# GpSimd's gather program written out flat, its row numbers read from where they are made, in a graph network on one core

## The chip, the core and the metric

The kernel runs on one core of a Trainium2 chip. The core has five engines that work through lists of instructions of their own and wait for each other by semaphores: TensorE (PE, matrix products), VectorE (DVE), ScalarE (ACT), GpSimd (POOL), and SyncE (SP), which here only issues transfers. The metric is the device time of one execution in microseconds (us). Before the change it is 2609.44 us, the median of three runs (2608.43 to 2609.91).

## What is computed

The reference has two layers over a graph with 50,000 nodes and 25,000 edges, whose rows have 128 floats. Cut to what matters:

```python
# layer A: three SAGE convolutions, then x + h, then a layer norm
mean = segment_sum(x[src], dst) / max(count, 1)        # 25,000 rows gathered by src
h = mean @ Wl.T + bl + x @ Wr.T                         # relu after the first and the second
x = layernorm(x + h3)
# layer B: attention over the edges, grouped by src, then a layer norm
q, k, v = (x @ Wq)[src], (x @ Wk)[dst], (x @ Wv)[dst]
attn = softmax over the edges of one src of (einsum(q, k + edges @ Wek) * scale) @ W_exp
out = (v_nodes - segment_sum(attn * (v + edges @ Wev), src)) @ W_out
x = layernorm(x + out)
```

## The kernel before, in words

The edges are sorted on the core first (DVE and PE, the first 160 us). From then on the kernel works in chunks of 512 edges (49 chunks, `NC`) or 512 nodes (98 chunks), each chunk as four tiles of 128 rows (`TPC`), in these stages:

- **mean0, mean1, mean2**: the three mean passes over the edge chunks. POOL gathers the 512 rows of a chunk with four indirect transfers into one of eight slots of `GX` (`gather`, L656 to L659); PE transposes them (L869), DVE sums segments with a scan and scales, SP stores the result. mean0 gathers rows of the input `x` by sorted src. While it runs, PE and DVE also look up, for each edge, in which row the neighbours' mean will stand; the places go to `lookup`. mean1 and mean2 gather from the tables that the passes before stored, by `lookup`. Beside mean1 and mean2, PE, ACT and DVE run all 98 node chunks through the three layers ("dense").
- **dst**: for the nodes that receive edges, POOL gathers rows of `x` (4 transfers a chunk), PE, ACT and DVE compute the full row, and POOL scatters it into `x_prime` with 4 more (`put`, L700 to L715; `settle`, L717, hands the slot back once they have landed).
- **attend**: POOL gathers the edge's own row, the src row and the dst row of each edge: 12 transfers a chunk. PE, ACT and DVE do the attention and, beside it, the output of all nodes.
- **rest**: SP loads the rows of nodes with edges again and POOL scatters them into the output, 4 transfers a chunk.

Every engine has its order of work written out by hand. `run` (L111) takes stages with a lead (how many steps ahead of the loop's step a stage works), writes the first and the last steps out, and puts the steps between in a loop on the engine itself, eight chunks to one turn of the loop. In such a loop the chunk's number is a register, so a transfer can't name the column of row numbers directly. POOL therefore copies the row numbers of a block of four chunks (`BLOCK`) out of the tables `col_i` and `lookup` into small tiles with fixed places (`idx_a` to `idx_d`, L643 to L650) one step ahead of the block's first gather; one copy a block in the mean passes and in rest, two in dst, three in attend. A block's copy in a mean pass waits until PE has transposed chunk c+3-8 (`mean_stage`, L664), so that all four places of its tile are free; in mean1 it also waits for the looked-up places of the whole block. Each gather then waits for its copy (`idx_ready`) and until its own slot of `GX` is free.

Of the kernel before, what the change touches and what calls it, by code (L numbers as in the profile page):

```python
# [6 lines left out]
I32 = mybir.dt.int32  # L7
# [4 lines left out]
P = 128  # L12
TPC = 4
CH = P * TPC
U = 8
BLOCK = 4
MARKS = 8
MARK_TILES = 200
LAG = 6
# [120 lines left out]
def take_cols(ap, start, n):  # L140
    return ap[:, start:start + n] if isinstance(start, int) else ap[:, bass.ds(start, n)]
# [6 lines left out]
def gnn_kernel(nc, x, src, dst, ea, Wl0, bl0, Wr0, Wl1, bl1, Wr1, Wl2, bl2, Wr2,  # L148
# [5 lines left out]
    NC = -(-E // CH)  # L154
# [21 lines left out]
    with ExitStack() as ctx:  # L176
        def sb(name, shape, dt=F32):
            return ctx.enter_context(nc.sbuf_tensor(name, shape, dt))

        def sem(name):  # L180
            return ctx.enter_context(nc.semaphore(name))
# [51 lines left out]
        col_i = sb("col_i", [P, 6, LINE], I32)  # L233
        lookup = sb("lookup", [P, LINE], I32)
# [26 lines left out]
        assert xn_used[0] <= U * CH  # L261

        GX = sb("GX", [P, U, TPC, D])
        idx_a = sb("idx_a", [P, U, TPC], I32)
        idx_b = sb("idx_b", [P, U, TPC], I32)
        idx_c = sb("idx_c", [P, U, TPC], I32)
        idx_d = sb("idx_d", [P, U, TPC], I32)
# [52 lines left out]

        CONST = 10
        go = sem("go")
        held = {e: sem(f"held_{e}") for e in ("sp", "pool", "dve")}
        pool_const = sem("pool_const")
        keys_loaded = sem("keys_loaded")
        w_loaded = sem("w_loaded")
# [44 lines left out]
        POOLED = [*MEANS, ("dst", NC)]  # L371
        idx_ready = signal("idx_ready", U, 1, POOLED + ATT)
        put_ready = signal("put_ready", U, 1, DST + REST)
# [66 lines left out]
        def hold(eng, name):  # L440

            eng.sem_inc(held[name], 1)
# [180 lines left out]
        def _(pool):  # L623
# [28 lines left out]
            def block_of(f):  # L652

                return lambda c: f(c) if c.u % BLOCK == 0 else None

            def gather(buf, table, idx, c, sig):  # L656
                for t in range(TPC):
                    pool.indirect_dma_start(buf[:, c.slot(U), t, :], None, table,  # L658
                                            bass.IndirectOffsetOnAxis(ap=idx[:, c.slot(U), t:t + 1], axis=0)).then_inc(sig.of(c), 16)  # L659


            pool.wait_ge(value_kept, 1)

            def mean_stage(c):  # L664
                end = c.ahead(BLOCK - 1)
                pool.wait_ge(m_turned.of(end), m_turned.after(end, U))
                if c.phase == "mean1":
                    more = BLOCK - 1 if not isinstance(c.j, int) else min(BLOCK, NC - c.index()) - 1
                    pool.wait_ge(look_done.of(c), look_done.after(At("mean0", c.j, c.u + more)))
                stage(c, idx_ready, (idx_a, col_i[:, V_SRC_A, :] if c.phase == "mean0" else lookup[:, :]))  # L670
# [12 lines left out]


            def dst_stage(c):
                end = c.ahead(BLOCK - 1)
                pool.wait_ge(t_done.of(end), t_done.after(end, U))
                hold(pool, "pool")
                stage(c, idx_ready, (idx_a, col_i[:, V_DST_A, :]))

            def dst_gather(c):
                pool.wait_ge(idx_ready.of(c), idx_ready.after(c))
                pool.wait_ge(added.of(c), added.after(c, U))
                hold(pool, "pool")
                gather(GX, x, idx_a, c, gathered)

            def put_stage(c):
                stage(c, put_ready, (idx_b, col_i[:, V_PUT_A if c.phase == "dst" else V_PUT_B, :]))

            def put(c):  # L700
                pool.wait_ge(put_ready.of(c), put_ready.after(c))
                if c.phase == "dst":
                    if isinstance(c.j, int) and c.index() == 0:
                        x_out.end(pool, "dense")
                    pool.wait_ge(n_done.of(c), n_done.after(c))
                    table, rows = xp, normed[:, c.slot(4), :, :]
                else:
                    pool.wait_ge(x_in.of(c), x_in.after(c))
                    table, rows = out, XN[:, c.slot(U), :, :]
                hold(pool, "pool")  # L710
                for t in range(TPC):
                    pool.indirect_dma_start(table,  # L712
                                            bass.IndirectOffsetOnAxis(ap=idx_b[:, c.slot(U), t:t + 1], axis=0),
                                            rows[:, t, :], None,
                                            bounds_check=N - 1, oob_is_err=False).then_inc(put_done.of(c), 16)  # L715

            def settle(c):  # L717
                pool.wait_ge(put_done.of(c), put_done.after(c))
                hold(pool, "pool")
# [9 lines left out]
            def rows_used(c):  # L729

                item = c.item(3, 2)
                pool.wait_ge(a_turned.of(item), a_turned.after(item, 3 * U))

            def att_stage(c):
                rows_used(c.ahead(BLOCK - 1))
                hold(pool, "pool")
                stage(c, idx_ready, (idx_c, col_i[:, V_SRC_B, :]), (idx_a, col_i[:, V_ID_B, :]), (idx_d, lookup))

            def att_gather(c):
                pool.wait_ge(idx_ready.of(c), idx_ready.after(c))  # L740
                rows_used(c)
                hold(pool, "pool")
# [818 lines left out]
```

## Time and profile before

| | us |
|---|---|
| median of three runs | 2609.44 |
| time of the profiled execution | 2609.47 |
| its span in the trace | 2607.7 |
| POOL busy | 1783.1 |
| PE busy | 1774.1 |
| DVE busy | 1720.8 |
| ACT busy | 1140.7 |

The span begins with the first instruction in the trace and ends with the last one; 1.8 us of the execution's time lie outside it. A busy share near 68% on three engines at once does not tell which of them sets the pace: the stages have to be read one by one.

### The profile page before, as it was taken

Reading aid. Unit: us, or ns where it says so; the run is one execution under the profiler, and the core shown is the slowest. Engines: PE = TensorE matmul, PEld = TensorE weight load, DVE = VectorE, ACT = ScalarE, POOL = GpSimd, SP = SyncE. Lnnn points to the kernel's source line nnn. Section 1 sums busy time; section 2 is a strip of 40 time slices with the busy share of each in tenths; the row PEclk is TensorE's granted clock in tenths of the full one; section 3 lists DMA queues with packets and bytes.
Section 4 is the critical chain, followed back from the end, with each engine's and each line's share of the span. In section 5 each row is a group of like instructions: output and inputs, shape, how many; then the busy total and the mean of one; then the engine's idle time right before and its main releaser. Section 6 shows DMA issues by size and latency. Waiting matters only on the chain.

```text
span 2607.7 us, 42523 instructions
## 1 busy us (share of the span) xinstructions
PE 1774.1 (68%) x9906; PEld 1260.5 (48%) x9906; DVE 1720.8 (66%) x5656; ACT 1140.7 (44%) x2655; POOL 1783.1 (68%) x1895
## 2 busy tenths in 40 slices
PE   4655667999979997677767664888878778770000
PEld 2334655666656665555555543555555555540000
DVE  7777886888868887655555542889788878780000
ACT  7951111555545554222222223767666666650000
POOL 0047776577757776477777777777777777766776
PEclk7558998999989999788888886999999999985555
DMA  0025665677657775544444613455444445433231
GB/s 22 1 56 153 169 161 137 183 201 201 189 172 202 201 202 168 157 125 128 130 129 130 174 44 122 150 156 152 143 149 149 145 143 156 141 97 109 92 92 51
DMA packets 367154, 357.18 MB, mean 137 GB/s; under 512 B 46580, under 2 KB 289151, under 8 KB 367011
## 3 DMA queue, kind: packets, MB, share of 16 engines
q1 hardware_dynamic: 310562, 246.60, 32.1%
q0 software_dynamic: 56448, 109.10, 15.7%
q14 instruction: 106, 0.86, 0.1%
q8 instruction: 38, 0.62, 0.1%
HBM read 232.89 MB, written 129.24 MB: 139 GB/s over the span
## 4 chain that ended last, share of the span: by engine, by line
POOL 28%; issue 24%; DVE 19%; PE 13%; ACT 9%; DMA 5%; DVEq 1%; POOLq 1%; ACTq 0%; SPq 0%
POOL hsrc L658 11%; POOL GX L658 11%; DVE stats L1333 4%; POOL out_dram L712 4%; PE bank L835 3%; DMA GX<-in_x_dram,idx_a 3%; DVE prod L1378 2%; ACT hsrc L1048 2%; DVE res L1325 2%; PE bank L839 2%; PE bank L909 2%; ACT normed L1003 2%; PE bank L757 2%; DVE mv L1338 2%; ACT normed L1004 2%
## 5 line engine op out<-in xcount | busy, mean ns | idle before, releaser
L658 POOL DMA_INDIRECT GX<-mean_product,idx_a x392 | 422.4, 1078 | 124.0 <-issue 115.7
L658 POOL DMA_INDIRECT GX<-in_x_dram,idx_a x392 | 378.8, 966 | 117.8 <-issue 109.4
L835 PE MATMUL bank<-h,wt 128*128 128x512 f32 x588 | 323.9, 662 | 0.9 <-ACT h L1022 0.9
L1033 ACT ACTIVATE logv<-mv,eps 128x4 f32<-128x4 f32 x245 | 72.2, 295 | 488.7 <-DVE mv L1338 488.7
L712 POOL DMA_INDIRECT x_prime<-normed,idx_b x196 | 199.0, 1015 | 86.0 <-issue 79.8
L712 POOL DMA_INDIRECT out_dram<-XN,idx_b x196 | 192.9, 984 | 75.7 <-issue 64.0
L658 POOL DMA_INDIRECT hsrc<-x_prime,idx_d x196 | 189.2, 965 | 59.7 <-issue 59.7
L658 POOL DMA_INDIRECT GX<-in_edge_attr_dram,idx_a x196 | 188.9, 964 | 58.6 <-issue 54.4
L658 POOL DMA_INDIRECT hsrc<-x_prime,idx_c x196 | 185.5, 946 | 59.7 <-issue 59.7
L1371 DVE TENSOR_TENSOR_SCAN seg<-flag,seg,hsrc 128x512 f32<-128x512 bf16 x98 | 126.2, 1288 | 84.0 <-ACT hsrc L1048 84.0
L855 PEld LDWEIGHTS bank<-wt,h 128*128 128x128 f32 x1176 | 150.6, 192 | 47.9 <-issue 45.4
L1128 ACT ACTIVATE normed<-bank,shift,rstd 128x128 f32<-128x128 f32 x392 | 147.4, 456 | 44.3 <-DVE shift L1529 44.1
L880 PE MATMUL bank<-wt,seg 128*128 128x128 f32 x1176 | 160.9, 281 | 6.9 <-DVE prod L1378 4.5
L757 PE MATMUL bank<-ident,hsrc 128*128 128x128 f32 x468 | 86.6, 317 | 115.7 <-DMA hsrc<-x_prime,idx_d 51.6
L1320 DVE TENSOR_TENSOR res<-bank,GX 128x512 f32<-128x512 f32 x49 | 33.9, 692 | 196.5 <-PE bank L855 196.3
L757 PE MATMUL bank<-ident,GX 128*128 128x128 f32 x392 | 72.0, 314 | 133.3 <-DMA GX<-in_x_dram,idx_a 133.2
L1349 DVE TENSOR_SCALAR normed<-res,mv,rstd 128x128 f32<-128x128 f32 x588 | 161.4, 356 | 0.0
L839 PEld LDWEIGHTS bank<-ident,hsrc 128*128 128x128 f32 x784 | 128.3, 232 | 68.2 <-issue 68.2
L757 PE MATMUL bank<-ident,XN 128*128 128x128 f32 x784 | 130.2, 293 | 38.5 <-DMA XN<-x_prime 24.3
L855 PE MATMUL bank<-wt,h 128*128 128x128 f32 x1176 | 155.2, 275 | 0.8 <-ACT h L1022 0.8
L880 PEld LDWEIGHTS bank<-wt,seg 128*128 128x128 f32 x1176 | 146.8, 196 | 13.4 <-DVE seg L1371 12.8
L869 PE MATMUL bank<-ident,GX 128*128 128x128 f32 x588 | 94.9, 285 | 85.7 <-ACT hsrc L1048 43.1
(222 smaller groups left out, 4578.5 us busy)
## 6 DMA issues: line engine op xcount, KB each, us to landing
mean_product<-prod SPq DMA_DIRECT2D x147, 256.0 KB
hsrc<-mean_product SPq DMA_DIRECT2D x147, 256.0 KB, 4.4
XN<-in_x_dram SPq DMA_DIRECT2D x98, 256.0 KB
x_prime<-normed SPq DMA_DIRECT2D x98, 256.0 KB
XN<-x_prime SPq DMA_DIRECT2D x98, 256.0 KB
out_dram<-normed SPq DMA_DIRECT2D x98, 256.0 KB
flag<-same_dst_row SPq DMA_DIRECT2D x147, 128.0 KB, 3.8
XN<-low_row SPq DMA_DIRECT2D x98, 128.0 KB, 3.7
```

Source lines behind the costliest of these rows:

```text
L658: pool.indirect_dma_start(buf[:, c.slot(U), t, :], None, table, bass.IndirectOffsetOnAxis(ap=idx[:, c.slot(U), t:t + 1], axis=0)).then_inc ...
L712: pool.indirect_dma_start(table, bass.IndirectOffsetOnAxis(ap=idx_b[:, c.slot(U), t:t + 1], axis=0), rows[:, t, :], None, bounds_check=N - ...
L757: return pe.transpose(dst, src, ident[0:src.shape[0], 0:src.shape[0]])
L835: last = pe.matmul(psum[:, :], wt[:, T_R[i], :], before[:, c.slot(2), :], start=True, stop=not dst_phase)
L839: last = pe.matmul(psum[:, t * P:(t + 1) * P], PL[:, c.slot(U), i, t, :], ident[:, :], start=False, stop=t == TPC - 1)
L855: last = pe.matmul(y[:, t * P:(t + 1) * P], h2[:, c.slot(2), t * P:(t + 1) * P], wt[:, T_R[2], :], start=False, stop=t == TPC - 1, skip_gr ...
L869: last = pe.matmul(psum[:, t * P:(t + 1) * P], GX[:, c.slot(U), t, 0:D], ident[:, :], is_transpose=True, start=t == 0, stop=c.phase == "me ...
L880: last = pe.matmul(bank[3 + c.slot(2)][:, t * P:(t + 1) * P], seg[:, c.slot(2), t * P:(t + 1) * P], wt[:, T_L[int(c.phase[-1])], :], start ...
L1128: last = act.activation(normed[:, node.slot(4), t, :], norm_rows(node)[:, t, :], ACT.Identity, bias=shift[:, s, t:t + 1], scale=rstd[:, s, ...
L1333: last = dve.bn_stats(stats[:, s, t, :], rows[:, t, :])
L1349: last = dve.tensor_scalar(normed[:, c.slot(4), t, :], norm_rows(c)[:, t, :], mv[:, s, t, 0:1], rstd[:, s, t:t + 1], ALU.subtract, ALU.mult)
L1371: dve.tensor_tensor_scan(seg[:, c.slot(2), :], flag[:, c.slot(4), :], rows, seg[:, before.slot(2), CH - 1:CH], ALU.mult, ALU.add).then_inc ...
```

## The change

POOL's five `run` calls become calls of a new function that writes every step of a phase as an instruction of its own, so that the chunk's number is known when the program is built. With that the copies of row numbers go away: each indirect transfer names its column in `col_i` or `lookup` directly. The waits for copies, the copies' own waits (for the chunk three further on) and POOL's counting increments (`hold`) go with them. In mean1 the wait for looked-up places stands at each chunk and names that chunk alone. The order of the transfers, their number and their sizes stay; the other engines' programs stay as they are.

```diff
-BLOCK = 4
...
+def unrolled(phase, stages, count):
+
+    for s in range(-max(lead for lead, _ in stages), count):
+        for lead, f in stages:
+            if 0 <= s + lead < count:
+                f(At(phase, (s + lead) // U, (s + lead) % U, s + lead == count - 1))
...
-            def stage(c, signal_, *copies):
...
-                first, count = c.slot(U), BLOCK if not isinstance(c.j, int) else min(BLOCK, NC - c.index())
-                for to, cols in copies:
-                    last = pool.tensor_copy(to[:, first:first + BLOCK, :].rearrange("p c t -> p (c t)"),
-                                            take_cols(cols, c.index() * TPC, BLOCK * TPC))
-                last.then_inc(signal_.of(c), count)
...
-            def gather(buf, table, idx, c, sig):
+            def gather(buf, table, cols, c, sig):
                 for t in range(TPC):
+                    at = c.index() * TPC + t
                     pool.indirect_dma_start(buf[:, c.slot(U), t, :], None, table,
-                                            bass.IndirectOffsetOnAxis(ap=idx[:, c.slot(U), t:t + 1], axis=0)).then_inc(sig.of(c), 16)
+                                            bass.IndirectOffsetOnAxis(ap=cols[:, at:at + 1], axis=0)).then_inc(sig.of(c), 16)
...
-            def mean_stage(c):
-                end = c.ahead(BLOCK - 1)
-                pool.wait_ge(m_turned.of(end), m_turned.after(end, U))
...
             def mean_gather(c):
-                pool.wait_ge(idx_ready.of(c), idx_ready.after(c))
                 pool.wait_ge(m_turned.of(c), m_turned.after(c, U))
-                hold(pool, "pool")
-                gather(GX, x if c.phase == "mean0" else prod_table[int(c.phase[-1]) - 1], idx_a, c, gathered)
+                if c.phase == "mean0":
+                    gather(GX, x, col_i[:, V_SRC_A, :], c, gathered)
+                else:
+                    if c.phase == "mean1":
+                        pool.wait_ge(look_done.of(c), look_done.after(At("mean0", c.j, c.u)))
+                    gather(GX, prod_table[int(c.phase[-1]) - 1], lookup, c, gathered)
...
-                run(pool, f"mean{i}", [(1, block_of(mean_stage)), (0, mean_gather)], NC)
+                unrolled(f"mean{i}", [(0, mean_gather)], NC)
...
             def dst_gather(c):
-                pool.wait_ge(idx_ready.of(c), idx_ready.after(c))
                 pool.wait_ge(added.of(c), added.after(c, U))
-                hold(pool, "pool")
-                gather(GX, x, idx_a, c, gathered)
+                gather(GX, x, col_i[:, V_DST_A, :], c, gathered)
...
-            run(pool, "dst", [(8, block_of(dst_stage)), (7, dst_gather), (2, block_of(put_stage)), (1, put),
-                              (0, settle)], NC)
+            unrolled("dst", [(7, dst_gather), (1, put), (0, settle)], NC)
...
-                gather(GX, ea, idx_a, c, ea_got)
-                gather(GP, xp, idx_c, c, gathered)
-                gather(GD, xp, idx_d, c, dst_got)
-
-            run(pool, "attend", [(7, block_of(att_stage)), (6, att_gather)], NC)
+                gather(GX, ea, col_i[:, V_ID_B, :], c, ea_got)
+                gather(GP, xp, col_i[:, V_SRC_B, :], c, gathered)
+                gather(GD, xp, lookup, c, dst_got)
+
+            unrolled("attend", [(6, att_gather)], NC)
...
-            run(pool, "rest", [(4, block_of(put_stage)), (3, put), (0, settle)], NC)
+            unrolled("rest", [(3, put), (0, settle)], NC)
```

On POOL, in the loop of the first mean pass, a row is one instruction or several equal ones (x3), and the semaphores that it waits for stand behind it. Before, the copy of a block's row numbers stands between the gathers of two chunks, with register arithmetic for its address and its wait:

```order
L674 REGISTER_ALU [waits idx_ready0]
L658 DMA GX<-in_x_dram,idx_a 128x128 [waits m_turned0]
L658 DMA GX<-in_x_dram,idx_a 128x128 x3
L666 REGISTER_ALU
L648 ISA [waits m_turned0]
L648 COPY idx_a<-col_i 128x16
L673 REGISTER_ALU
L674 REGISTER_ALU [waits idx_ready0]
L658 DMA GX<-in_x_dram,idx_a 128x128 [waits m_turned0]
L658 DMA GX<-in_x_dram,idx_a 128x128 x3
```

Now the same place reads:

```order
L646 DMA GX<-in_x_dram,col_i 128x128 [waits m_turned0]
L646 DMA GX<-in_x_dram,col_i 128x128 x3
L646 DMA GX<-in_x_dram,col_i 128x128 [waits m_turned0]
L646 DMA GX<-in_x_dram,col_i 128x128 x3
L646 DMA GX<-in_x_dram,col_i 128x128 [waits m_turned0]
L646 DMA GX<-in_x_dram,col_i 128x128 x3
```

The copy and its wait are gone, and each chunk's first gather carries the wait for its own slot of `GX`.

On POOL in attend (`hsrc` is the memory in which the src and dst rows land), before, at a block's three copies:

```order
L658 DMA hsrc<-x_prime,idx_d 128x128 x4
L732 REGISTER_ALU
L648 ISA [waits a_turned0]
L648 COPY idx_c<-col_i 128x16
L648 ISA
L648 COPY idx_a<-col_i 128x16
L648 ISA
L648 COPY idx_d<-lookup 128x16
L740 REGISTER_ALU
L658 DMA GX<-in_edge_attr_dram,idx_a 128x128 [waits idx_ready0,a_turned0]
```

and now, at the same place:

```order
L646 DMA hsrc<-x_prime,lookup 128x128 x4
L646 DMA GX<-in_edge_attr_dram,col_i 128x128 [waits a_turned0]
L646 DMA GX<-in_edge_attr_dram,col_i 128x128 x3
L646 DMA hsrc<-x_prime,col_i 128x128 x4
L646 DMA hsrc<-x_prime,lookup 128x128 x4
```

The three copies between the last gather of one chunk and the first of the next are gone; the order of the gathers is the same.

## Rows read from the trace of the kernel before

**Rows 1.** The page: span, busy time by engine, chain that ended last by engine.

```profile
span 2607.7 us, 42523 instructions
PE 1774.1 (68%) x9906; PEld 1260.5 (48%) x9906; DVE 1720.8 (66%) x5656; ACT 1140.7 (44%) x2655; POOL 1783.1 (68%) x1895
POOL 28%; issue 24%; DVE 19%; PE 13%; ACT 9%; DMA 5%; DVEq 1%; POOLq 1%; ACTq 0%; SPq 0%
```

**Rows 2.** Windows by stage: length, busy (instructions) by engine, clock, DMA share, GB/s.

```profile
160.00:424.00 264.00, 155.20 (x1341) 140.84 (x1341) 215.52 (x665) 35.34 (x65) 189.64 (x209) 0.89 0.58 148
...
1096.00:1577.00 481.00, 322.79 (x1737) 243.77 (x1735) 254.91 (x1046) 130.92 (x272) 368.83 (x387) 0.82 0.43 122
1577.00:2327.00 750.00, 593.82 (x3088) 411.13 (x3088) 603.01 (x1921) 491.07 (x1208) 570.77 (x628) 0.94 0.49 146
...
2360.00:2608.00 248.00, 0.00 (x0) 0.00 (x0) 0.00 (x0) 0.00 (x0) 183.10 (x195) 0.50 0.28 86
```

**Rows 3.** Waits over the span: who waited for what, us, times, longest.

```profile
PE bank L757 <- DMA GX<-in_x_dram,idx_a: 133.2, 40, 7.8
PE bank L757 <- DMA hsrc<-x_prime,idx_d: 51.6, 18, 5.6
PE bank L869 <- ACT hsrc L1048: 43.1, 86, 2.0
PE bank L869 <- DMA GX<-in_x_dram,idx_a: 36.1, 20, 2.4
...
POOL idx_a L648 <- PE bank L873: 37.8, 9, 15.6
```

**Rows 4.** POOL's timeline in attend: start, duration, [idle before]; 1914.74 follows a loop's jump.

```profile
1868.04 0.94 POOL L658 DMA_INDIRECT hsrc<-x_prime,idx_d  x1 [0.30 <-issue]
1868.98 0.21 POOL L648 COPY idx_c<-col_i 128x16 int32 x1
...
1869.26 0.19 POOL L648 COPY idx_d<-lookup 128x16 int32 x1
1869.61 0.97 POOL L658 DMA_INDIRECT GX<-in_edge_attr_dram,idx_a  x1 [0.16 <-POOL idx_d L648]
...
1914.74 1.10 POOL L658 DMA_INDIRECT GX<-in_edge_attr_dram,idx_a  x1 [0.30 <-issue]
```

**Rows 5.** POOL's timeline in the first mean pass, at the one block copy that waited.

```profile
219.19 0.19 POOL L648 COPY idx_a<-col_i 128x16 int32 x1 [1.59 <-PE bank L869]
220.11 0.96 POOL L658 DMA_INDIRECT GX<-in_x_dram,idx_a  x1 [0.72 <-POOL idx_a L648]
```

**Rows 6.** POOL's timeline in dst, a gather behind a copy and one without.

```profile
1100.59 0.22 POOL L648 COPY idx_a<-col_i 128x16 int32 x1
1100.97 1.01 POOL L658 DMA_INDIRECT GX<-in_x_dram,idx_a  x1 [0.17 <-DVE normed L1349]
...
1111.27 0.99 POOL L658 DMA_INDIRECT GX<-in_x_dram,idx_a  x1 [0.30 <-issue]
```

**Rows 7.** POOL's timeline in rest, in the steps that are written out already.

```profile
2567.11 0.22 POOL L648 COPY idx_b<-col_i 128x16 int32<-128x16 int32 x1
2567.49 0.99 POOL L712 DMA_INDIRECT out_dram<-XN,idx_b  x1 [0.16 <-POOL idx_b L648]
2568.79 0.98 POOL L712 DMA_INDIRECT out_dram<-XN,idx_b  x1 [0.30 <-issue]
```

**Rows 8.** POOL's timeline at the start of attend, behind the landing of dst's scatters.

```profile
1578.17 0.20 POOL L648 COPY idx_c<-col_i 128x16 int32<-128x16 int32 x1 [1.75 <-DMA x_prime<-normed,idx_b]
...
1579.51 1.00 POOL L658 DMA_INDIRECT GX<-in_edge_attr_dram,idx_a  x1 [0.88 <-POOL idx_d L648]
```

**Rows 9.** Waits of DVE in attend, and busy time while DVE runs the sort's written-out code.

```profile
DVE hsrc L1461 <- issue: 12.1, 4, 3.3
...
9.00:160.00 151.00, 97.02 (x445) 46.28 (x445) 121.61 (x314) 143.84 (x385) 0.05 (x1) 0.60 0.04 10
```

More of the change, by code:

```diff
@@ L263, in gnn_kernel @@
         GX = sb("GX", [P, U, TPC, D])
[L264 to L267, printed above, removed]
         flag = sb("flag", [P, 4, CH], BF16)
@@ L322, in gnn_kernel @@
         go = sem("go")
-        held = {e: sem(f"held_{e}") for e in ("sp", "pool", "dve")}
+        held = {e: sem(f"held_{e}") for e in ("sp", "dve")}
         pool_const = sem("pool_const")
@@ L370, in gnn_kernel @@
         ATT2, ATT3 = [("attend", 2 * NC)], [("attend", 3 * NC)]
-        POOLED = [*MEANS, ("dst", NC)]
-        idx_ready = signal("idx_ready", U, 1, POOLED + ATT)
-        put_ready = signal("put_ready", U, 1, DST + REST)
         gathered = signal("gathered", U, 64, MEANS + DST + ATT, 0)
@@ L681, in _ @@
                     pool.wait_ge(zero_out, 16 * (4 + 2 * ZEROS // P))
-                run(pool, f"mean{i}", [(1, block_of(mean_stage)), (0, mean_gather)], NC)
-            def dst_stage(c):
-                end = c.ahead(BLOCK - 1)
-                pool.wait_ge(t_done.of(end), t_done.after(end, U))
-                hold(pool, "pool")
-                stage(c, idx_ready, (idx_a, col_i[:, V_DST_A, :]))
+                unrolled(f"mean{i}", [(0, mean_gather)], NC)
             def dst_gather(c):
-                pool.wait_ge(idx_ready.of(c), idx_ready.after(c))
                 pool.wait_ge(added.of(c), added.after(c, U))
-                hold(pool, "pool")
-                gather(GX, x, idx_a, c, gathered)
-            def put_stage(c):
-                stage(c, put_ready, (idx_b, col_i[:, V_PUT_A if c.phase == "dst" else V_PUT_B, :]))
+                gather(GX, x, col_i[:, V_DST_A, :], c, gathered)
             def put(c):
-                pool.wait_ge(put_ready.of(c), put_ready.after(c))
                 if c.phase == "dst":
-                    if isinstance(c.j, int) and c.index() == 0:
+                    if c.index() == 0:
                         x_out.end(pool, "dense")
                     pool.wait_ge(n_done.of(c), n_done.after(c))
-                    table, rows = xp, normed[:, c.slot(4), :, :]
+                    table, rows, cols = xp, normed[:, c.slot(4), :, :], col_i[:, V_PUT_A, :]
                 else:
                     pool.wait_ge(x_in.of(c), x_in.after(c))
-                    table, rows = out, XN[:, c.slot(U), :, :]
-                hold(pool, "pool")
+                    table, rows, cols = out, XN[:, c.slot(U), :, :], col_i[:, V_PUT_B, :]
                 for t in range(TPC):
-                    pool.indirect_dma_start(table,
-                                            bass.IndirectOffsetOnAxis(ap=idx_b[:, c.slot(U), t:t + 1], axis=0),
+                    at = c.index() * TPC + t
+                    pool.indirect_dma_start(table, bass.IndirectOffsetOnAxis(ap=cols[:, at:at + 1], axis=0),
                                             rows[:, t, :], None,
@@ L718, in settle, with att_gather @@
                 pool.wait_ge(put_done.of(c), put_done.after(c))
-                hold(pool, "pool")
                 pool.sem_inc(put_free.of(c), 1)
             m_turned.end(pool, "mean2")
-            run(pool, "dst", [(8, block_of(dst_stage)), (7, dst_gather), (2, block_of(put_stage)), (1, put),
-                              (0, settle)], NC)
+            unrolled("dst", [(7, dst_gather), (1, put), (0, settle)], NC)
             put_done.end(pool, "dst")
             look_done.end(pool, "dst")
-            def rows_used(c):
+            def att_gather(c):
                 item = c.item(3, 2)
                 pool.wait_ge(a_turned.of(item), a_turned.after(item, 3 * U))
[L734 to L742, printed above, removed]
-                gather(GX, ea, idx_a, c, ea_got)
-                gather(GP, xp, idx_c, c, gathered)
-                gather(GD, xp, idx_d, c, dst_got)
-            run(pool, "attend", [(7, block_of(att_stage)), (6, att_gather)], NC)
+                gather(GX, ea, col_i[:, V_ID_B, :], c, ea_got)
+                gather(GP, xp, col_i[:, V_SRC_B, :], c, gathered)
+                gather(GD, xp, lookup, c, dst_got)
+            unrolled("attend", [(6, att_gather)], NC)
             x_out.end(pool, "attend")
-            run(pool, "rest", [(4, block_of(put_stage)), (3, put), (0, settle)], NC)
+            unrolled("rest", [(3, put), (0, settle)], NC)
             put_done.end(pool, "rest")
```

6 lines of the change are left out of this document (removed).

## The prediction

> **What bounds the kernel now.** I read the page first. Three engines are busy for two thirds of the span [rows 1], so the shares say nothing yet; the chain that ended last does: 28% of it is POOL and 24% "issue", more than any other engine. I then cut the span into its stages [rows 2] and asked in each who waits for whom [rows 3]. The reader is to see four different things.
>
> In the first mean pass PE waits 36.1 us for gathered rows of `x`, in 20 waits; by PE's timeline nearly all of them lie in its second half, where PE has caught up with POOL. Its end is set by the last gather. In the second and third mean passes PE never waits for a gather: no such line stands among its waits, while it waits 86 times for ScalarE (43.1 us) and POOL waits 37.8 us for PE, by far the most of it there. Those passes are paced by PE, DVE and ACT, and POOL stands ready. In dst PE waits 133.2 us for gathers in 40 of 49 chunks, in attend 51.6 us in 18. In rest no other compute engine runs at all [rows 2]. So POOL's throughput sets the pace of the first pass (from its middle on), of dst, attend and rest.
>
> In those stages the timeline of POOL is one row pattern over and over: a transfer of 0.94 us into the core or 0.98 us out of it, 0.30 us idle, the next transfer [rows 4, 6, 7]. What interrupts the pattern is the block copies.
>
> **What the loops cost.** At a jump back to the loop's head, the one ahead of the gather at 1914.74, the idle time is the usual 0.30 us [rows 4]. In the steps that were already written out it is 0.30 us as well, and the transfer takes the same 0.98 us [rows 7]. Register arithmetic, counting increments and the branch run on POOL's sequencer under the 0.94 us of the transfer before them. Removing them: 0 us. That cover is gone only where POOL starts from idle, five times in the whole program.
>
> On DVE a loop does cost: four idle stretches ahead of L1461, in its loop of attend, last 12.1 us together, 3.0 us each [rows 9]. If each of POOL's 30 turns (six loops of five) held such a stretch, 90 us could go. POOL's own row has 0.30 us at its jump [rows 4], so I take 0 and leave the 90 us to a rival. The Trainium skill speaks for that rival: its page "Runtime: NRT & Kernel Launch", section "Instruction fetch mechanics", says that instructions are prefetched in order and that a taken branch to code outside the two pages at hand waits for a fetch. [...]
>
> **What the copies cost, stage by stage.** A copy delays the next transfer by what lies between the two beyond 0.30 us, and the transfer after it runs a little longer.
>
> - attend: from the first copy's start (1868.98, where the transfer before ends) to the next gather (1869.61) 0.63 us pass in place of 0.30, and that gather takes 0.97 in place of 0.94: 0.36 us a block [rows 4]. Blocks begin at chunks 0, 4, ... 48; twelve follow the start: 12 x 0.36 = 4.3 us.
> - dst: 1100.97 - 1100.59 = 0.38 in place of 0.30, and 1.01 in place of 0.99: rounded down 0.09 us [rows 6]. Eleven copies for gathers stand behind the first scatter: 1.0 us. Eleven for scatters, at the 0.08 us of the next item: 0.9 us.
> - rest: 2567.49 - 2567.11 = 0.38 in place of 0.30 and 0.99 in place of 0.98 give 0.09 us, of which I take 0.08 for the rounding [rows 7]. Eleven of them stand behind the last wait for SP's loads: 0.9 us.
> - first mean pass: eleven ordinary copies at dst's 0.09: 1.0 us. The twelfth is dearer. The copy at 219.19 waited 1.59 us for PE, because it needs the slot four chunks further than the gather behind it does; with 0.19 for itself and 0.72 until the gather, POOL stood 2.5 us in place of 0.3 [rows 5]: 2.2 us. After the change the gather that follows waits for a chunk that PE turned long before, and the gather which truly needs the chunk PE was late with comes four chunks (20 us) later. So that stall doesn't move, it goes: 3.2 us in all. What is late next is the pass's look-ups, which lag only once POOL is earlier by PE's 36.1 us of waits [rows 3]; 3.2 us is far from that.
> - starts from idle: at the start of attend three copies begin at 1578.17, and 0.88 us behind the last one the gather starts [rows 8]. A gather that starts from idle will need much of that anyway; I take 0.4 us for the copies' own time (bounds: 0, and all of 1579.51 - 1578.17 = 1.3).
> - second and third mean pass: 0. POOL's waits there (37.8 us) move from the copies to the gathers, and PE, DVE and ACT keep the pace. If that cover were gone, POOL's 26 copies would count at 0.09: 2.3 us. The wait for looked-up places at each chunk is of this kind too: the pass starts when the first one's sums have all been stored, by when the first places have long been there.
>
> The order of POOL's transfers does not change, SP's queue is untouched, and behind a waiting gather stand only POOL's later transfers, as before.
>
> **The sum.** 4.3 + 1.9 + 0.9 + 3.2 + 0.4 = 10.7 us. The profiled execution took 2609.47 us, 1.8 of it outside the span of 2607.7 and 0.03 from the median of the runs: 2609.47 - 10.7 = **2598.8 us**, 0.41% less.
>
> **What the trace does not show.** First, a transfer that reads its row numbers from `col_i` or `lookup`. The nearest rows are the transfers by `idx_c`, `idx_d` and `idx_a`, three tiles at different places, all 0.94 us, and the 0.97 us of the first one behind a copy [rows 4]. Lower bound 0, as three tiles read alike; upper bound 0.03 us on each of the 1,372 transfers of the four POOL-paced stages: 41 us. The addresses differ and nothing else, so I take 0. Second, POOL's long straight program, 2,347 instructions by the built program where 1,191 stood in loops. Lower bound 0: DVE ran the sort's written-out code, 314 busy instructions and more waits in 151 us, faster than POOL will run [rows 9], and its waits in that stretch hold not one "issue". The upper bound is the second rival.
>
> **The rivals.**
> 1. *Given back.* The freed time is taken up elsewhere: in attend PE, ACT and DVE become the pace, and in the first pass the look-ups do. For it: PE waits for a gather in attend in only 18 of 49 chunks, so the two are near each other. Against it: those waits sum to 51.6 us against 4.3 [rows 3]. Without attend's 4.3 and the first pass's 3.2 the sum is 3.2 us: 2606.3.
> 2. *Starved of instructions*, the one that ends slower. POOL's list, now run once from end to end, has to be fetched all the way. DVE stalls 3.0 us four times in attend, in a loop of five turns; 1,921 busy instructions over 49 chunks are 314 for a turn of eight [rows 2, 9]. At one stall for so many, 2,347 instructions make 7.5 stalls, 22 us; 78% of POOL's transfers lie in the stages that it paces: 17 us, and 2609.5 - 10.7 + 17 = 2615.8. Against it: the written-out sort, which showed none; DVE's stalls come with its jumps. With 0.78 x 7.5 = 5.9 stalls on the path it decides from 10.7 / 5.9 = 1.8 us a stall on.
> 3. *Slower indices.* Transfers by `col_i` take 0.03 us longer: +41 - 10.7, 2640. It decides from 0.008 us a transfer on.
> 4. *A shorter pause.* With no register work and no increments the 0.30 us shrinks to the 0.16 us behind a copy [rows 4]: 0.14 x 1,372 = 192 us more, 2407. Against it: 0.30 us in written-out steps too [rows 7].
> 5. *Jumps that stalled.* POOL's 30 turns held the 90 us after all: 2509. Against it: the 0.30 us at the jump [rows 4].
>
> **Chances.** Forecast 0.72; given back 0.12, of which half stays within 0.2% (5.2 us, about what a measurement of this kernel can tell from no change); starved 0.08 and slower indices 0.04, of which a small part lands inside 0.2%; shorter pause 0.03; jumps 0.01. That makes faster 0.81, same 0.09, slower 0.10. The forecast's own range is 2594 to 2603: below, if attend's start gives 1.3 and PE-paced passes 2.3; above, if the first pass's 3.2 is not passed on. To hold 8 in 10 it reaches to the given-back case: 2594 to 2607.
>
> **What would show it.** No copy on POOL; 0.30 us between transfers in all stages and 0.94 us for a gather in attend; attend shorter by 4 us from first to last gather, dst by 2, rest by 1; the last gather of the first pass 3 us earlier and no idle stretch of POOL near 219; the second and third pass as long as before, with POOL's waits for PE at gathers. It would be wrong if "issue" stretches of 1 to 3 us stood on POOL at even distances, if 0.94 became 0.97, or if attend kept its length while PE's waits for gathers shrank.

## The result, and the profile after

The changed kernel takes 2592.13 us (median of four runs, 2590.3 to 2594.45), the kernel before 2608.93 in the same session: ratio 0.9938 with a 95% interval of 0.9921 to 0.9955. The forecast was 2598.8 us with a range of 2594 to 2607. The sign was right, the gain was about half as large again as forecast, and the time fell below the range.

The profiled execution took 2590.57 us. Its page answers to [rows 1] (busy time, share and instructions by engine; the chain that ended last):

```profile
span 2588.8 us, 41275 instructions
...
PE 1762.8 (68%) x9906; PEld 1253.0 (48%) x9906; DVE 1720.0 (66%) x5656; ACT 1141.7 (44%) x2655; POOL 1762.6 (68%) x1778
...
DVE 24%; issue 20%; POOL 20%; PE 10%; ACT 5%; DMA 4%; DVEq 1%; ACTq 0%; POOLq 0%; SPq 0%
```

POOL has 117 busy instructions less: every copy, and nothing else. The shares of the engines hardly move; in the chain that ended last POOL and "issue" fall from 28% and 24% to 20% each, and DVE rises from 19% to 24%. What changed is read from POOL's timeline, stage by stage (start, duration, the row, idle time before it and what ended that). In attend, against [rows 4], between the last gather of one chunk and the first of the next:

```profile
1867.42 0.94 POOL L646 DMA_INDIRECT hsrc<-x_prime,lookup  x1 [0.30 <-issue]
1868.66 0.95 POOL L646 DMA_INDIRECT GX<-in_edge_attr_dram,col_i  x1 [0.30 <-issue]
```

The three copies and the 0.16 us behind them are gone; the pace is the old 0.94 and 0.30 us. A transfer that reads its row numbers from `col_i` or `lookup` costs what one from a small tile did. In the first mean pass, against [rows 5], at its end and at the start of the second:

```profile
217.80 0.94 POOL L646 DMA_INDIRECT GX<-in_x_dram,col_i  x1 [0.30 <-issue]
219.05 0.94 POOL L646 DMA_INDIRECT GX<-in_x_dram,col_i  x1 [0.30 <-issue]
...
405.73 0.94 POOL L646 DMA_INDIRECT GX<-in_x_dram,col_i  x1 [0.30 <-issue]
419.20 0.94 POOL L646 DMA_INDIRECT GX<-mean_product,lookup  x1 [12.53 <-DMA mean_product<-prod]
```

No stall stands near 219, and the pass runs through without one. In dst's end and attend's start, against [rows 8], and in rest, against [rows 7]:

```profile
1562.89 0.98 POOL L683 DMA_INDIRECT x_prime<-normed,col_i  x1 [0.30 <-issue]
1566.07 0.99 POOL L646 DMA_INDIRECT GX<-in_edge_attr_dram,col_i  x1 [2.19 <-issue]
...
2314.14 0.98 POOL L683 DMA_INDIRECT out_dram<-XN,col_i  x1 [0.30 <-issue]
2320.19 1.43 POOL L683 DMA_INDIRECT out_dram<-XN,col_i  x1 [5.07 <-DMA XN<-attended]
...
2331.90 0.98 POOL L683 DMA_INDIRECT out_dram<-XN,col_i  x1 [6.42 <-DMA XN<-attended]
...
2342.93 0.98 POOL L683 DMA_INDIRECT out_dram<-XN,col_i  x1 [6.19 <-DMA XN<-attended]
...
2578.44 0.98 POOL L683 DMA_INDIRECT out_dram<-XN,col_i  x1 [0.30 <-issue]
```

The waits that answer to [rows 3] (who waited for what: us, times, longest):

```profile
PE bank L714 <- DMA GX<-in_x_dram,col_i: 133.5, 41, 6.3
...
PE bank L714 <- DMA hsrc<-x_prime,lookup: 62.1, 22, 4.9
...
PE bank L826 <- ACT hsrc L1005: 43.4, 86, 2.1
...
POOL GX L646 <- PE bank L830: 22.8, 5, 21.5
...
POOL out_dram L683 <- DMA XN<-attended: 17.7, 3, 6.4
...
PE bank L826 <- DMA GX<-in_x_dram,col_i: 15.9, 9, 2.2
```

PE still waits for gathers in dst and in attend, so POOL still sets their pace. In the first pass PE's waits for gathers fell from 36.1 us in 20 waits to 15.9 in 9, though the pass became only some 4 us shorter. Part of what went came back as PE's waits for DVE in the look-ups: between 160 and 440 us of the span they grew from 40.3 to 52.2 us. So the 36.1 us were not all room ahead of the look-ups, as the forecast took them to be.

The second and third pass still hold PE's 86 waits for ACT. But POOL's waits for PE did not move from the copies to the gathers, as was forecast. They are gone from inside the passes, and the waits at the ends grew:

```profile
524.33 1.78 POOL L646 DMA_INDIRECT GX<-mean_product,lookup  x1 [0.30 <-issue]
...
732.24 0.94 POOL L646 DMA_INDIRECT GX<-mean_product,lookup  x1 [41.42 <-DMA mean_product<-prod]
...
1026.12 0.94 POOL L646 DMA_INDIRECT GX<-in_x_dram,col_i  x1 [21.53 <-PE bank L830]
```

The third pass's first gather waits 41.4 us for the table that the second pass stores (20.9 with copies), and dst's first gather 21.5 us for PE (11.5). With copies POOL was held back in small pieces as well. Without them no pause inside a pass exceeds 0.31 us, and its pace there comes from gathers that run long: 69 of the 392 take 1.40 to 1.89 us in place of 0.94, at most one in a chunk and at changing places in it. The kernel before has 69 such gathers too.

### The profile page after: what moved, and what is told of

The parts are those of the page before. It is cut to its first block, busy times and chain, and to the rows that moved or that the text cites. A ratio compares the mean times of both kernels' runs of the same rounds, so it can differ in the third digit from the quotient of the medians.

```text
span 2588.8 us, 41275 instructions
## 1 busy us (share of the span) xinstructions
PE 1762.8 (68%) x9906; PEld 1253.0 (48%) x9906; DVE 1720.0 (66%) x5656; ACT 1141.7 (44%) x2655; POOL 1762.6 (68%) x1778
## 4 chain that ended last, share of the span: by engine, by line
DVE 24%; issue 20%; POOL 20%; PE 10%; ACT 5%; DMA 4%; DVEq 1%; ACTq 0%; POOLq 0%; SPq 0%
POOL GX L646 6%; POOL hsrc L646 6%; DVE stats L1290 6%; POOL out_dram L683 5%; ACT hsrc L1005 2%; DVE mv L1295 2%; DVE prod L1335 2%; POOL x_prime L683 2%; PE bank L792 2%; DVE res L1282 2%; PE bank L714 2%; PE bank L796 2%; ACT logv L990 1%; DMA x_prime<-normed,col_i 1%; DMA GX<-in_x_dram,col_i 1%
## 5 line engine op out<-in xcount | busy, mean ns | idle before, releaser
L646 POOL DMA_INDIRECT GX<-in_x_dram,col_i x392 | 378.1, 964 | 292.2 <-issue 266.1
L646 POOL DMA_INDIRECT GX<-mean_product,lookup x392 | 425.1, 1085 | 172.8 <-issue 117.0
L683 POOL DMA_INDIRECT x_prime<-normed,col_i x196 | 198.9, 1015 | 87.8 <-issue 51.8
L683 POOL DMA_INDIRECT out_dram<-XN,col_i x196 | 193.0, 985 | 76.4 <-issue 47.8
L646 POOL DMA_INDIRECT hsrc<-x_prime,lookup x196 | 190.2, 970 | 59.7 <-issue 59.7
L646 POOL DMA_INDIRECT GX<-in_edge_attr_dram,col_i x196 | 188.6, 962 | 61.6 <-issue 59.5
L646 POOL DMA_INDIRECT hsrc<-x_prime,col_i x196 | 186.2, 950 | 59.7 <-issue 59.7
L714 PE MATMUL bank<-ident,GX 128*128 128x128 f32 x392 | 73.2, 318 | 133.5 <-DMA GX<-in_x_dram,col_i 133.5
L714 PEld LDWEIGHTS bank<-ident,XN 128*128 128x128 f32 x784 | 99.7, 149 | 92.2 <-issue 90.5
```

What stands on the lines that cost most here:

```text
L683: pool.indirect_dma_start(table, bass.IndirectOffsetOnAxis(ap=cols[:, at:at + 1], axis=0), rows[:, t, :], None, bounds_check=N - 1, oob_is ...
L714: return pe.transpose(dst, src, ident[0:src.shape[0], 0:src.shape[0]])
```

## The experiments

They had to tell where the unforecast part of the gain comes from. One finding stood ahead of them: by the two first profiles, the stretch from the last gather of the first pass to PE's first rows of the second was some 4 us shorter, where the forecast had 0. Theory A says that this belongs to the change, theory B that it was chance in the one profiled execution. All ratios are to the kernel before, run on the same chip.

**Half of the change each.** In a version of the kernel in which loops and copies can be kept for each phase by itself, two lists choose. The mean passes alone as in the change:

```diff
+LOOPS = ('dst', 'attend', 'rest')
+COPIES = ('dst', 'attend', 'rest')
```

> Only the three mean passes are written out and read their row numbers where they are made; dst, attend and rest keep loops and copies. Theory A (the step 'second and third mean pass and what lies between: 0' missed something lasting: before, PE loses its clock at the end of the first pass, around 413 and 440 us, because it is kept waiting for gathers): faster than the kernel before by 8 to 9 us (3.2 forecast for the first pass, some 5 more by the start of the second), and PE's granted clock holds there. Theory B (that dip was one execution's chance): faster by 3 to 4 us only.

Measured: 2601.01 us, ratio 0.9972 (0.9960 to 0.9984), some 7 us. The other half, with `mean0`, `mean1`, `mean2` in both lists:

> Only dst, attend and rest are written out and read their row numbers directly; the mean passes keep loops and copies. Theory A: faster by 9 to 10 us, of which dst 3.5 in place of the forecast 1.9. Theory B (the missing 6 us of the forecast lie in these stages and the mean passes give only their 3.2): faster by 13 to 14 us. The forecast's own terms give 7.5.

Measured: 2596.21 us, ratio 0.9963 (0.9950 to 0.9976), some 10 us. Each half gave more than its terms of the forecast (3.2 and 7.5) by its median. The intervals, some 4 to 10 us and 6 to 13 us, hold theory A's figures and only touch theory B's (3 to 4, 13 to 14). But PE's clock did not hold in the mean-pass half (granted 0.81 from 396 to 405 us and 0.83 from 405 to 415), which speaks against theory A. They also show a start from idle side by side. The mean-pass half keeps the copies at attend's start:

```profile
1569.98 0.97 POOL L751 DMA_INDIRECT x_prime<-normed,idx_b  x1 [0.31 <-issue]
1572.70 0.20 POOL L659 COPY idx_c<-col_i 128x16 int32<-128x16 int32 x1 [1.75 <-DMA x_prime<-normed,idx_b]
...
1574.04 1.01 POOL L674 DMA_INDIRECT GX<-in_edge_attr_dram,idx_a  x1 [0.88 <-POOL idx_d L659]
```

and the other half does not:

```profile
1569.84 0.98 POOL L751 DMA_INDIRECT x_prime<-normed,col_i  x1 [0.30 <-issue]
1573.11 0.99 POOL L674 DMA_INDIRECT GX<-in_edge_attr_dram,col_i  x1 [2.29 <-issue]
```

From the last scatter's end to the first gather 3.09 us pass with copies and 2.29 without (2.19 in the changed kernel): 0.8 to 0.9 us, where the forecast took 0.4.

**Loops away, copies kept**: `LOOPS = ()`, and all phases in `COPIES`.

> Every phase of GpSimd is written out without loops, but all copies of row numbers and their waits stay. Theory A (the copies are worth everything, the loops nothing): within 2 us of the kernel before, with 0.30 us between transfers, the stall near 219 us still there. Theory C (the loops' increments and jumps cost what the forecast did not count): faster by 6 us or so, which is what the forecast missed.

Measured: 2607.94 us, ratio 0.9997 (0.9988 to 1.0006). By the interval the loops are worth at most 3 us, by the median 1; the gain hangs on the copies and their waits, and theory C is out. The stall is there, and longer than in [rows 5]:

```profile
220.28 0.19 POOL L659 COPY idx_a<-col_i 128x16 int32<-128x16 int32 x1 [2.84 <-PE bank L911]
221.08 0.96 POOL L674 DMA_INDIRECT GX<-in_x_dram,idx_a  x1 [0.61 <-POOL idx_a L659]
222.35 0.95 POOL L674 DMA_INDIRECT GX<-in_x_dram,idx_a  x1 [0.30 <-issue]
```

**The changed kernel again.**

> The changed kernel once more, for a narrower interval and a second profile. Both theories: 16 to 18 us faster than the kernel before (ratio 0.993 to 0.994). If PE's clock between 396 and 455 us stays as high as in the first profile of the changed kernel, A gains; if it dips in one and not in the other, B does.

Measured: 2592.22 us, ratio 0.9949 (0.9935 to 0.9963), some 13 us where 16 to 18 were expected; the medians differ by 15.7. Its clock dips from 405 to 415 us (0.85), where the first profile has 1.00; the first has 0.93 and 0.87 between 425 and 442 us, where this one has 1.00. Neither moved the last gather, the look-ups or PE's first rows of the second pass by more than 0.4 us.

**The kernel before again**, with no edit, for a second profile.

> The kernel before, unchanged, for a second profile of it. Theory A2 (the first profile of it held some 3 us of chance between the end of the first pass's look-ups and PE's first transposition of gathered rows in the second pass, 24.0 us against 20.7 to 21.3 in the four experiments so far): that stretch takes 21 us, the profiled span is 2604 to 2606 us, the median 2607 to 2609. Theory B2 (the slow rows of PE there come with the loops and copies of the mean passes): 24 us again.

Measured: 2608.91 us, ratio 0.9999 (0.9990 to 1.0008); the stretch, taken from the end of the last look-up but one to PE's first gathered rows, takes 20.8 us. The first profile's 24.0 us were chance. The whole span is only 0.9 us shorter (2606.8, where 2604 to 2606 was expected), as other stages came out longer. In the first profile PE ran at the start of the dense work (windows: length, PE busy, granted clock, DMA share, GB/s) as

```profile
434.00:442.00 8.00, 5.03 (x23) 0.76 0.53 163
442.00:450.00 8.00, 7.66 (x20) 0.60 0.69 241
```

and with the row

```profile
445.98 3.16 PE L835 MATMUL bank<-h,wt 128*128 128x512 f32 x4
```

while the second profile of the same program has

```profile
434.00:442.00 8.00, 4.20 (x26) 1.00 0.56 166
442.00:450.00 8.00, 7.68 (x36) 1.00 0.72 235
```

```profile
444.11 1.96 PE L836 MATMUL bank<-h,wt 128*128 128x512 f32 x4 [0.32 <-ACT h L1018]
```

A granted clock of 0.60 means most of that stretch at the lower of the two levels, 1.2 GHz. Theory B holds here: 3 of the 4 us were no gain.

**The stall alone.** Loops away, copies kept, but the tile of the mean passes' row numbers gets sixteen places, so that a copy needs a chunk that was turned eight chunks earlier.

```diff
-        idx_a = sb("idx_a", [P, U, TPC], I32)
+        idx_a = sb("idx_a", [P, 2 * U, TPC], I32)
...
-                pool.wait_ge(m_turned.of(end), m_turned.after(end, U))
+                pool.wait_ge(m_turned.of(end), m_turned.after(end, 2 * U))
```

> Every phase written out without loops, all copies kept, but the tile of row numbers of the mean passes has sixteen places, so that a block's copy waits for a chunk that PE turned long ago. Theory A2 (the stall of 2.2 us at the copy near 219 does not move, it goes): no idle stretch of POOL above 0.5 us in the first pass, its last gather 2.2 to 3.3 us earlier than with the copies and eight places (410.8 to 411.9), so near 408.6; 2 to 3 us faster than before. Rival (the stall is handed on to the next gather that needs PE): 410.8 or later, no gain.

Measured: 2606.43 us, ratio 0.9991 (0.9981 to 1.0001); by its runs alone the gain isn't sure, by its profile the step is:

```profile
217.40 0.21 POOL L662 COPY idx_a<-col_i 128x16 int32<-128x16 int32 x1
217.77 0.96 POOL L677 DMA_INDIRECT GX<-in_x_dram,idx_a  x1 [0.16 <-POOL idx_a L662]
...
220.29 0.94 POOL L677 DMA_INDIRECT GX<-in_x_dram,idx_a  x1 [0.30 <-PE bank L914]
```

The copy no longer waits, and nothing behind it does. From first gather to last the pass takes 247.1 us, against 249.4 to 250.6 in the four profiles with copies and eight places and 245.6 to 245.9 in the seven without copies. So the stall is worth 250.0 - 247.1 = 2.9 us and the copies' own time 247.1 - 245.7 = 1.4 us, both by the one profile with sixteen places.

**The wait at each chunk of the second pass.** In the changed kernel, POOL waits once for all look-ups instead.

```diff
                     m_stored.end(pool, f"mean{i - 1}")
+                    look_done.end(pool, "mean0")
```

> The changed kernel, but GpSimd waits for all looked-up places of the first pass before the second pass's first gather, in place of a wait at each chunk. Theory A2 (that wait is worth nothing, since PE's first transposition of gathered rows comes some 20 us after the last look-up): the first gather of the second pass moves from 419 to 431 us, PE's first transposition stays at 451, the time stays within 2 us of the changed kernel: ratio 0.993 to 0.995 to the kernel before. Rival (the early start of the second pass is part of the gain): 5 to 12 us slower than the changed kernel.

Measured: 2592.36 us, ratio 0.9939 (0.9925 to 0.9952), the changed kernel's own. POOL starts the second pass 13.4 us later:

```profile
405.52 0.95 POOL L646 DMA_INDIRECT GX<-in_x_dram,col_i  x1 [0.30 <-issue]
432.64 0.94 POOL L646 DMA_INDIRECT GX<-mean_product,lookup  x1 [26.17 <-issue]
```

and PE turns that pass's first rows when it did in the changed kernel, at 450.76 against 451.19 us:

```profile
431.71 3.42 SPq L537 DMA_DIRECT2D XN<-in_x_dram  x7
...
450.76 0.60 PE L827 MATMUL bank<-ident,GX 128*128 128x128 f32 x4
```

So the finer wait for looked-up places is worth nothing that shows, and the start of the second pass hangs on something else: SP's loads for the dense work, the first row above, ahead of which SP waits for the last look-up (`look_done.end` on SP, between the two passes; the last look-up starts at 431.43).

**A shorter tail of look-ups.** In the changed kernel, `LAG = 3` in place of 6.

> The changed kernel with LAG = 3 for 6: in the first mean pass the look-ups run three chunks nearer behind the sums of gathered rows. Theory A2 (the second pass's dense work starts when the last look-up is done, so the tail of look-ups behind the last gather, 23.5 us, is on the path whole): look-ups done 6 to 7 us earlier, 3 x 2.2 us of the tail's pace, everything behind it as much earlier; 2585 to 2587 us, ratio 0.991 to 0.992. Rival (PE, with fewer chunks turned ahead, falls behind the gathers and the last gather comes later): the last gather moves from 406.5 to 409 or later, no gain.

Measured: 2591.9 us, ratio 0.9935 (0.9921 to 0.9948). The last look-up but one of the pass, in the changed kernel at 429.77 us, and PE's first rows of the second pass:

```profile
423.48 0.17 DVE L1389 CAST lookup<-XN 128x4 int32<-128x4 f32 x1 [0.15 <-DVE XN L1382]
...
445.36 0.60 PE L826 MATMUL bank<-ident,GX 128*128 128x128 f32 x4
```

The last gather stays at 406.3, the look-ups end 6.3 us earlier and the dense work starts 5.8 us earlier: the mechanism is as stated, and what moves the look-ups is passed on to the start of the second pass. It is not passed on whole to the end: of the 5 to 7 us that were expected (2585 to 2587), the medians show 0.5 us against the kernel with one wait, which the intervals cannot tell from nothing. By the profile, dst's first scatter comes 2.4 us earlier than in the changed kernel's first profile (1084.2 against 1086.6), rest's end 2.8 us.

**The loads of rest.** In the changed kernel three stretches of 17.7 us together are left in rest, where POOL waits for loads of `attended`. SP issues one load of rest at each of attend's last four steps; now it issues eight in all, three, three and two at the first three of these steps.

```diff
-EARLY = 4
+EARLY = 8
...
-                if isinstance(c.j, int) and c.index() >= NC - EARLY:
-                    one = At("rest", 0, c.index() - (NC - EARLY))
+                for at in range(EARLY):
+                    if isinstance(c.j, int) and c.index() == NC - 4 + at // 3:
+                        one = At("rest", 0, at)
```

> The changed kernel with the first eight loads of rest, in place of four, issued among the last steps of attend (three, three and two at a step). In the changed kernel POOL stands idle three times there for loads of 'attended', 5.1 + 6.4 + 6.2 = 17.7 us. Theory A3 (rest is POOL's alone, so every idle stretch of it counts): those stretches go, rest ends 17 us earlier, some 2575 us, ratio 0.987 to 0.988. Rival (the loads then queue behind each other or behind the gathers, and the wait moves to the ninth chunk or into attend): 2583 us or more.

Measured: 2577.8 us, ratio 0.9877 (0.9861 to 0.9894). Where the first stretch stood, and at the last scatter:

```profile
2315.36 0.98 POOL L684 DMA_INDIRECT out_dram<-XN,col_i  x1 [0.30 <-issue]
2316.64 0.98 POOL L684 DMA_INDIRECT out_dram<-XN,col_i  x1 [0.30 <-issue]
...
2562.69 0.98 POOL L684 DMA_INDIRECT out_dram<-XN,col_i  x1 [0.30 <-issue]
```

Rest's 196 scatters run without a pause; the stage takes 252.2 us in place of 269.2.

**Both.** The eight loads with `LAG = 3`:

> The same with LAG = 3 as well. Theory A3: the two add up, since they lie in stages that follow each other; 17 us at rest and 5 us at the end of the first pass, some 2570 us, ratio 0.985 to 0.986. Rival (LAG's 5 us are lost again in dst, where GpSimd sets the pace): as the kernel with the eight loads alone, 2575 us.

Measured: 2574.15 us, ratio 0.9859 (0.9843 to 0.9876), the fastest kernel of this study. What `LAG` adds, 0.9859 against 0.9877, is not sure, as the two intervals overlap from 0.9861 to 0.9876: its 5 us at the start of the second pass are not shown whole in the time, as with `LAG` alone.

## Why the forecast fell short

The stages, from the first and last rows of each in POOL's timeline (us; "with" are the five profiles in which a stage keeps its copies, four in the first pass, where the sixteen places stand apart; "without" the others with the same code in that stage):

| stage | forecast | with copies | without | gain |
|---|---|---|---|---|
| first gather of the first pass, at | 0 | 161.3 to 161.5 | 160.4 to 160.9 | 0.7 |
| first pass, first gather to last | 3.2 | 249.4 to 250.6 | 245.6 to 245.9 | 4.3 |
| from there to PE's first rows of the second | 0 | 44.4 to 48.5 | 44.3 to 46.4 | 0 |
| from there to dst's first scatter | 0 | 636.4 to 638.1 | 635.1 to 638.8 | 0 |
| dst, first scatter to last | 1.9 | 479.6 to 481.1 | 475.4 to 480.6 | 2.5 |
| start of attend | 0.4 | 3.1 | 2.2 to 2.3 | 0.9 |
| attend, first gather to last | 4.3 | 746.8 to 749.0 | 740.9 to 743.9 | 5.0 |
| from there to rest's 17th scatter | 0 | 37.6 to 39.2 | 37.7 to 38.3 | 0.4 |
| rest behind it | 0.9 | 230.3 to 232.4 | 231.4 to 231.6 | 0.7 |
| sum | 10.7 | | | 14.5 |

(The gain is the difference of the means; in the last row, with its one short value, that of the medians. The two rows whose gain is put at 0 have differences of less than 1 us within spreads of 2 to 4.)

**What held.** *The loops, 0 us*: shown by the kernel without loops and with copies. But the row that the forecast took for a jump was none: the gather at 1914.74 begins the chunk after it. In attend POOL's branch instructions stand at 1777.22, 1899.54, 2021.86, 2143.62 and 2266.21 us, and the next gather behind the second one is

```profile
1899.76 0.94 POOL L658 DMA_INDIRECT GX<-in_edge_attr_dram,idx_a  x1 [0.30 <-issue]
```

At all 30 branches of POOL's loops the pause ahead of the next transfer is 0.30 or 0.31 us, or a block's copy follows at once, so the conclusion stands. Nor does such work run under the transfer before it alone: the branch at 1899.54 lies in the pause, which begins when that transfer ends at 1899.46, and fits into its 0.30 us.

The rule cited there, that a taken branch out of the pages at hand waits for a fetch (the Trainium skill, "Runtime: NRT & Kernel Launch", "Instruction fetch mechanics"), speaks of targets outside those pages. No run shows whether any of POOL's jumps had such a target, so 0.30 us at the jump neither confirms nor refutes it.

*The transfer's price, its pause and the long straight program*: in the four stages that POOL paces the usual row stays 0.94 and 0.30 us, with no "issue" stretch but at starts from idle, so rivals 2 to 5 did not happen.

*Second and third mean pass, 0 us*: from PE's first rows to its 43rd chunk the second takes 242 us with copies and without, and the wait at each chunk is worth nothing that shows, by the single wait for all look-ups. The reason given missed: POOL's waits did not move to the gathers.

*The stall goes and is not moved on*: shown by the sixteen places. *The first pass's gain is passed on*: as far as the start of the second pass, shown by `LAG`, since the dense work follows the last look-up; to the end, supported by the half with the mean passes alone, some 7 us faster. Rival 1, given back, did not happen: attend and the first pass kept their gains.

**What failed in the sum is the size of the terms, all in one direction.** The first and the second below are clear of the spread; the third and the fourth are larger than forecast only by their means.
1. *The first mean pass, 3.2 us*, measured 4.3. The stall was priced at 2.2 us from the one wait of 1.59 us in [rows 5]; that wait was 1.59, 2.53, 2.84 and 1.59 us in four profiles, and the stall is worth 2.9. In the two profiles with 1.59 the pass is 2.3 and 2.5 us longer than with sixteen places, so the price fitted the one wait that was read, and the longer waits were missing. The copies' own 1.0 us measured 1.4.
2. *The starts from idle*, 0.4 us for attend "for the copies' own time" and nothing for the first pass, measured 0.9 and 0.7. In the kernel before the copy that starts from idle ends a wait, and the first transfer pays once more behind it:

```profile
160.19 0.20 POOL L648 COPY idx_a<-col_i 128x16 int32<-128x16 int32 x1 [151.14 <-DVE col_i L1233]
161.45 1.18 POOL L658 DMA_INDIRECT GX<-in_x_dram,idx_a  x1 [1.06 <-issue]
```

Without it the first transfer pays alone:

```profile
160.78 1.15 POOL L646 DMA_INDIRECT GX<-in_x_dram,col_i  x1 [151.85 <-issue]
```

3. *attend, 4.3 us*, measured 5.0. The idle time between its transfers fell from 183.3 us (mean of five) to 178.9, 4.4 us; that is the priced part. The other 0.6 lies in the transfers' own durations, whose sums vary from 562.0 to 565.8 us between profiles, and is not settled. The traces show where they vary: in each of the twelve profiles 9 to 16 of the 588 transfers take over 1.2 us, and every one of these overlaps DVE's TENSOR_TENSOR `hsrc<-hsrc`, as only 17 to 19% of those under 1.0 us do. The profile with 9 has the smallest sum. That the one lengthens the other is not shown by an experiment.
4. *dst, 1.9 us*, measured 2.5, with a spread of 5 us among the profiles without copies: not settled to better than that.

Rest's start added 0.4 us more. Together 14.5 us, which lies within what the three timings of the changed kernel and its twin with one wait give (ratios 0.9938, 0.9949, 0.9939: 13 to 16 us). The difference of the medians is 16 to 17 us; 1 to 3 us of it has no place in the stages and stays open. Over the whole kernel's profiles alone (four with all copies, three without any and with the old `LAG` and loads) the two rows put at 0 are together some 3 us shorter without copies, within their spread, so the rest may lie there.

The range failed with the terms: its lower end came from two bounds only, attend's start and the second and third pass, which by themselves reach 2595.6 (2609.47 - 10.7 - 0.9 - 2.3). The stall, the one term that hung on the speed of two engines against each other, got no bounds. Of the 18.9 us between the spans of the first two profiles, 3 us were chance, in the stretch with the lower clock, and belong to no step.

## What to carry to other kernels

A small instruction ahead of each block of a steady queue costs its gap and little more; price the one that waits, or that starts the queue from idle, by itself, and give a stall that rests on a race of two engines a range, since the next execution shows another length. Before a wait is refined, look what its release would start: here POOL could begin the second pass 13 us later at no cost that showed, because PE came to it later still. When one engine has a stage to itself, each of its idle stretches is time, and the loads that would end them can be issued while the stage before still runs.

## What the runs showed of the hardware

- GpSimd's pause between 128-row indirect transfers hardly varies: the 196 of the first pass had 59.4 to 59.5 us of pauses between them in all seven profiles without copies there, 0.305 us each, in a straight program of 2,347 instructions as in loops of five turns. The transfer's own time is 0.94 us in most rows, but 1.40 to 1.89 us in 69 of the 392 gathers of the second and third pass. In the second pass, once all engines are at work (470 to 690 us), all 33 such gathers overlap DVE's `prod<-bank,col_f` and `res<-bank,XN`; of the 123 usual ones 4% and 31% do.
- From PE's first rows of the second pass to its 43rd chunk, 242 us, the ten profiles with `LAG = 6` agree within 0.2 us, with copies on GpSimd or without; the differences of 1 to 3 us arise where one stage gives way to the next. In one of them PE had the lower clock level in part (granted 0.60) and its four 512-column matmuls took 3.16 us in place of 1.96.
- A copy on GpSimd costs 0.08 us of pause when it stands between transfers ([rows 6, 7], 0.38 in place of 0.30), but the first transfer comes 0.7 us later when one copy (first pass) and 0.9 us later when three (attend) are the first instructions after idleness.
- DVE stood idle for 2.8 to 3.3 us behind four of the five branches of its loop in attend (1748.99, 1867.98, 1989.37 and 2114.69 us), while GpSimd's 30 branches cost nothing: a loop's price on one engine says nothing of its price on another.
